# A two-layer graph kernel: adjacency rows loaded in quarters, one mask transpose issued three slots earlier

**Trace summary.** How to read it: one execution, slowest core, us unless ns; L and a number is a source line. 1 busy time by engine, 2 the same in 40 slices (tenths; PEclk the granted TensorE clock), 3 DMA queues, 4 the chain that set the end, 5 groups by cost and what they waited for, 6 DMA issues and landing times.

```text
span 541.8 us, 8042 instructions
## 1 busy us (share of the span) xinstructions
PE 494.4 (91%) x3086; PEld 304.3 (56%) x3086; DVE 439.4 (81%) x641; ACT 416.5 (77%) x338; POOL 46.4 (9%) x52
## 2 busy tenths in 40 slices
PE   7999889697979858989998999999998889999997
PEld 6743336364636424555564665565665456667786
DVE  6587979897989279989898999998979898865141
ACT  3579979797989659999898899998989889711000
POOL 3100000020202020202020002012020202000000
PEclk8999999799989998999998999999999999999999
DMA  8027629999999969999999999999999999996031
GB/s 304 8 91 300 117 40 169 227 180 224 210 221 197 214 117 236 212 220 199 231 200 235 197 224 197 244 207 219 237 203 231 199 216 201 201 196 185 1 117 39
DMA packets 283910, 101.10 MB, mean 187 GB/s; under 512 B 270656, under 2 KB 281040, under 8 KB 281312
## 3 DMA queue, kind: packets, MB, share of 16 engines
q1 hardware_dynamic: 283840, 100.59, 90.5%
q10 hardware_dynamic: 32, 0.01, 0.0%
HBM read 28.58 MB, written 4.10 MB: 60 GB/s over the span
## 4 chain that ended last, share of the span: by engine, by line
ACT 26%; PE 23%; DMA 20%; issue 15%; DVE 14%; SPq 2%; DVEq 0%; ACTq 0%
DMA probs_hi_t<-probs_hi 15%; ACT logits L510 9%; ACT probs_hi L526 7%; ACT logits L518 7%; PE ps_q L722 6%; DVE logits L1016 5%; PE ps_q L771 4%; DVE probs_lo L1025 3%; PE ps_q L731 3%; PE ps_leaky L771 3%; PE ps_q L710 3%; DMA x<-in_x 2%; SPq L318 1%; PE ps_leaky L632 1%; DMA probs_lo_t<-probs_lo 1%
## 5 line engine op out<-in xcount | busy, mean ns | idle before, releaser
L722 PE MATMUL ps_q<-h_w_split,probs_hi_t 128*128 128x512 f16 x1024 | 238.6, 387 | 29.9 <-DMA probs_hi_t<-probs_hi 28.4
L722 PEld LDWEIGHTS ps_q<-h_w_split,probs_hi_t 128*128 128x128 f16 x1024 | 100.4, 100 | 147.2 <-DMA probs_hi_t<-probs_hi 33.3
L1025 DVE SCALAR_TENSOR_TENSOR probs_lo<-logits,small,probs_hi 128x2048 f16<-128x2048 f32 x64 | 150.3, 2349 | 2.3 <-ACT probs_hi L526 1.3
L526 ACT ACTIVATE probs_hi<-logits,small 128x2048 f16<-128x2048 f32 x64 | 127.6, 1993 | 28.3 <-DMA probs_hi_t<-probs_hi 26.5
L1016 DVE CUSTOM_DVE_ANT_0 logits<-logits,adj_rows 128x2048 f32<-128x2048 f32 x64 | 146.1, 2283 | 0.2 <-DMA adj_rows<-in_adj 0.2
L518 ACT ACTIVATE logits<-logits,small 128x2048 f32<-128x2048 f32 x64 | 127.6, 1994 | 12.8 <-DVE small L1016 12.6
L731 PE MATMUL ps_q<-h_w_split,probs_lo_t 128*128 128x256 f16 x1024 | 124.0, 275 | 4.8 <-DMA probs_lo_t<-probs_lo 4.8
L510 ACT ACTIVATE logits<-dst_rows,src_bias 128x2048 f32<-128x2048 f32 x63 | 125.5, 1992 | 0.0
L731 PEld LDWEIGHTS ps_q<-h_w_split,probs_lo_t 128*128 128x128 f16 x1024 | 100.3, 99 | 30.6 <-DMA probs_lo_t<-probs_lo 5.3
L710 PE MATMUL ps_q<-w_split,h_split 128*128 128x512 f16 x192 | 43.3, 379 | 4.5 <-DVE h_w_split L1006 4.4
L418 POOL TENSOR_SCALAR small<-small 128x1 f32<-128x1 f32 x16 | 5.5, 346 | 382.5 <-DVE small L1052 382.5
(11 more groups left out here) (136 smaller groups left out, 309.9 us busy)
## 6 DMA issues: line engine op xcount, KB each, us to landing
adj_rows<-in_adj SPq DMA_DIRECT2D x16, 1024.0 KB, 6.4
dst_rows<-dst_scratch SPq DMA_DIRECT2D x4, 1024.0 KB, 5.6
x_all<-in_x SPq DMA_DIRECT2D x4, 512.0 KB, 6.6
x<-in_x SPq DMA_DIRECT2D x16, 128.0 KB, 2.8
out<-out_rows SPq DMA_DIRECT2D x16, 128.0 KB, 1.8
x_scratch<-x SPq DMA_DIRECT2D x15, 128.0 KB, 2.8
w_raw<-in_L_gnn_W SPq DMA_DIRECT2D x1, 1024.0 KB, 8.0
probs_hi_t<-probs_hi SPq DMA_TRANSPOSE x64, 4.8
```

The lines of the kernel that those rows point to most:

```text
L526: nc.scalar.activation(PA[:, h % 2, :], E[:, h, :], ACT.Copy, scale=rinv[:, h:h + 1])\
L722: last = nc.tensor.matmul(ACC[parity][:, :], TA[:, e, b, :], H[:, h, b, :], start=(h == 0 and b == 0), stop=False)
L1025: nc.vector.scalar_tensor_tensor(PB[:, h % 2, :], E[:, h, :], rinv[:, h:h + 1], PA[:, h % 2, :], ALU.mult, ALU.subtract).then_inc(probs_lo ...
```

**Timings so far.**

- median of 3 runs: 547.31 us (546.33 to 550.45)
- profiled execution, its own time: 543.79 us
- its span: 541.8 us, mean granted TensorE clock 0.978
- TensorE busy: 494.4 us (91%)
- VectorE busy: 439.4 us (81%)
- ScalarE busy: 416.5 us (77%)
- DMA queue of the loop: 90.5% of 16 engines' span, 100.59 MB
- adjacency load, issue to landing (median): 1024 KB, 6.4 us
- transpose of a high half, issue to landing (median): 4.8 us

**Task.**

```python
h = jnp.maximum(_layernorm(x), 0.0)
# layer 0: attention with 4 heads of 256
ht = (h @ W).reshape(N, 4, 256).transpose(1, 0, 2)
src = jnp.einsum('hnd,hd->hn', ht, a[:, :256, 0])
dst = jnp.einsum('hnd,hd->hn', ht, a[:, 256:, 0])
e = leaky_relu(src[:, :, None] + dst[:, None, :], 0.01) + adj[None]
att = softmax(e, axis=-1)
x = x + jnp.einsum('hij,hjd->hid', att, ht).mean(axis=0)
# layer 1: mean over neighbours
h = jnp.maximum(_layernorm(x), 0.0)
A = (adj != 0)
x = x + A @ (h @ W1 + b1) / A.sum(axis=0)[:, None]
```

**Modification.** Each adjacency load of 128 x 2048 elements becomes four loads of 128 x 512. For block `ib + 2` the whole load was issued in the second slot of block `ib`; now its first part is issued in the last slot of block `ib - 1` and the others in the first three slots of block `ib`. The waits of the load stand ahead of its first part. The semaphore counts follow: 16 per part, 64 per block. The first mask transpose moves from the last slot of the fourth block (`ib == 3`, `h == 3`) to its first slot.

```diff
-            sp.dma_start(ADJ[:, 0, :], adj[0:P, :]).then_inc(adj_in[0], 16)
+            for part in range(4):
+                sp.dma_start(ADJ[:, 0, BANK * part:BANK * (part + 1)],
+                             adj[0:P, BANK * part:BANK * (part + 1)]).then_inc(adj_in[0], 16)
...
-            def load_adj(ib, parity):
-
-                if ib == 1:
+            def load_adj(ib, parity, part):
+
+                c = slice(BANK * part, BANK * (part + 1))
+                if ib == 1 and part == 0:
                     sp.wait_ge(pieces_ready, 1)
-                else:
+                if past(ib, 2) and part == 0:
                     sp.wait_ge(logits_ready, 4 * ib - 4)
                     sp.wait_ge(mask_rows_ready, ib - 1)
-                sp.dma_start(ADJ[:, parity, :], adj[ib * P:(ib + 1) * P, :]).then_inc(adj_in[parity], 16)
+                sp.dma_start(ADJ[:, parity, c], adj[ib * P:(ib + 1) * P, c]).then_inc(adj_in[parity], 16)
...
-                if h == 1 and ib + 2 < NB:
-                    load_adj(ib + 2, parity)
+                if h < 3 and ib + 2 < NB:
+                    load_adj(ib + 2, parity, h + 1)
+                if h == 3 and ib + 3 < NB:
+                    load_adj(ib + 3, 1 - parity, 0)
                 if h == 2:
                     load_residual(ib)
-                if ib == 3 and h == 3:
+                if ib == 3 and h == 0:
                     transpose_mask(0, 4, PT)
...
-            load_adj(1, 1)
+            for part in range(4):
+                load_adj(1, 1, part)
             transpose_hi(0, 0)
             transpose_lo(0, 0)
             transpose_hi(1, 1)
             transpose_lo(1, 1)
+
+            load_adj(2, 0, 0)
...
             def mask_rows(b, parity):
-                vec.wait_ge(adj_in[parity], 8 * (b - parity) + 16)
+                vec.wait_ge(adj_in[parity], 64 * (b // 2 + 1))
...
             def logits(u, ib, h, parity):
                 if h == 0:
-                    vec.wait_ge(adj_in[parity], 8 * (ib - parity) + 16)
+                    vec.wait_ge(adj_in[parity], 64 * (ib // 2 + 1))
```

**Outcome.** Slower: a run takes 2.3% more time than it did.

The changed kernel took 558.38 us (median of 4 runs, 557.54 to 560.29) against 546.82 us for the kernel before: a ratio of 1.0232, 95% interval 1.0192 to 1.0272. It is 2.3% slower where 1.9% faster was forecast.

The account below looks back on a forecast made before the run. In the attention loop no single engine was the limit, with the DMA share at its ceiling; gaps behind the one DMA queue were left to win. 8 + 4 - 1.5, about 10.5 us less, gave 537 us, range 529 to 546.

Parts of the forecast that it names:

- spreading the burst: In the attention loop, quartering the adjacency load shortens the high transpose's 5.91 us behind a whole load; 4 us of 24 gained.
- A quarter per slot adds about 0.9 us to each slot, most of which fits: In the attention loop, each slot takes a quarter of the adjacency load's 3.4 us excess, mostly without delay.
- this way of ending slower: In the loop's queue, sixty small loads between transposes cost more than sixteen large ones: about 553 us; slower by over 1%, 0.08.
- a fifth taken as exposed: Of 68 us lost in the queue at 60 adjacency parts, a fifth would show in the time: 14 us.
- the gaps "in which ScalarE and TensorE both stand still behind the one DMA queue": Attention-loop waits left to win: 23.6 us on ScalarE and 24.2 us on TensorE, the same gaps seen twice.
- The mask term: Fourth block: issuing the mask transpose in the first slot removes VectorE's 13.0 us and ScalarE's 8.5 us idle; 8 us gained.
- The 1.5 us ahead of the loop: Ahead of the loop, block 2's first quarter makes the queue wait for the first mask row; 1 to 2 us lost.

**Why the prediction was wrong.**

The forecast was 537 us, by three terms: 8 us gained from the mask transpose, 4 us gained from spreading the burst, 1.5 us lost ahead of the loop. The kernel took 558.4 us instead of 546.8.

**The main cause: three further plain loads a block, set one to a slot among the transposes of a full DMA queue.** They add 42 loads in the loop. The adjacency half of the change cost 18 us, of which a longer wait ahead of the loop explains 2.6; the rest, an estimated 15 us, is left to these loads. Taking the mask half alone gave 0.990 of the time before; adding to it 42 loads of 1 KB each in the slots that had no adjacency load, with no other edit, gave 1.029, so 21 us for 42 KB, or 0.5 us for each load. The changed kernel is at 1.023 with 42 further loads, which move no bytes more than before, an estimated 0.37 us each. With the four parts issued back to back in the old slot, and none ahead of the loop, the ratio was 1.004: the split costs about 0.18 us a load, and the alternation with transposes most of the rest. Cutting the parts by rows, so that each row's piece stays 8 KB long, gave 1.014, 5 us less than the changed kernel (uncertain by 3): the pieces of 2 KB are a smaller part of the price.

**The failed step was "A quarter per slot adds about 0.9 us to each slot, most of which fits".** It priced a load by its bytes, a quarter of 3.4 us, and found room in a slot whose DMA share already read 1.12. The four high transposes of a block took 5.3 us once, behind the whole load, and 2.4 us three times before, and 3.2 us four times after: 12.5 against 12.8 us. The burst was cut into four, but the sum was not less, and the issues of three more loads a block, 0.92 us each, came on top, of which shorter low transposes gave 0.9 back. So the 4 us of gain did not come, and the 42 loads cost about 15 us instead. The prediction did name this way of ending slower, at about 553 us, but gave it 8%; that the DMA share was at its ceiling stood in its first paragraph, and the gain was booked in spite of it. Its price there, 14 us, came near the measured 15 by a fifth taken as exposed, which no row gave.

**That less burst means less waiting took a symptom for a cost.** The prediction wanted to win the gaps "in which ScalarE and TensorE both stand still behind the one DMA queue". With the change ScalarE's wait for the high transposes did fall, from 23.6 to 6.2 us, and VectorE's wait for the adjacency rose from 0.2 to 50.7 us. The waiting moved from one engine to the other, and the total did not shrink. Two runs show it. With the fourth part issued a slot earlier VectorE's wait went away, and the time was 1.021, as good as unchanged. With the unsplit load issued a slot later, VectorE waited 30.6 us for it, and the time was 0.991, the same as without that delay (0.990); as that load then stood beside another one, up to an estimated 4 us of lateness could hide in it.

**The mask term was right in mechanism and too large.** The 13.0 us stall went away; alone it brought 1.0% (0.6 to 1.4%), about 5 us, not 8. The prediction took ScalarE's 8.5 us idle as lost for good. The traces fit a queue that makes up part of such a pause: with the mask transpose alone moved, the high transpose of block 5's first unit was issued at 202.71 us instead of 207.51, but that of block 15's at 462.74 instead of 464.78. A lead of 4.8 us shrank to 2.0. These are single traces, and no run isolates it.

**The 1.5 us ahead of the loop was right in mechanism and too small.** The prediction said that block 2's first part, issued ahead of the loop, makes the queue wait for the first mask row. The row of the kernel before, and behind it those of the changed kernel:

```profile
82.45 1.90 SPq L312 DMA_TRANSPOSE probs_hi_t<-probs_hi  x1
```

```profile
86.32 0.34 SPq L309 DMA_DIRECT2D adj_rows<-in_adj  x1
86.75 3.04 SPq L315 DMA_TRANSPOSE probs_hi_t<-probs_hi  x1
```

Counted from the first unit's high transpose, the third unit's was issued 29.3 us later in all three kernels with this early part and 26.7 us later in all five without it, so 2.6 us. In the changed kernel the fifth unit's was 4.9 us behind the kernel with the mask transpose alone, so the delay was not made up by then. What it adds to the whole time was not measured by a run of its own.

The Trainium skill, "DMA: Bandwidth & Descriptors", section "Bandwidth", advises batching DMAs to 1 MiB or more and says that transfers under 64 KB are dominated by descriptors. The trace agrees in direction: 1 MB landed 6.4 us after its issue, a quarter of it took 4.2 us, and 1 KB 2.3 us. The cost to the kernel is another number, 0.5 us for each 1 KB load.

What stays open is what happens at the change between a plain load and a transpose, and whether the engines or the issuing set the pace. Between 112 and 455 us the queue's rows leave gaps of 23 us in all in the kernel before and 16 us in the changed one, so the issuing is nearly without a pause, while the engines have short stretches with little to move. In one place of the run with tiny loads the rate fell to 0 to 44 GB/s for about 0.75 us around such a load; in the changed kernel the rate over the loop fell as well, from 212 to 204 GB/s between 120 and 450 us, but not by more such holes: slices of 0.25 us under 60 GB/s went from 134 to 85 of 1320, while the tiny loads raised them from 108 to 148. So one picture doesn't serve for both.

**What to carry to other kernels.**

Where the DMA share stands at its ceiling through a stage, count DMAs as well as bytes: here a load moved by one slot changed nothing, and each further load between transposes cost 0.4 to 0.5 us, with 256 KB or with 1 KB. Don't read a wait for a DMA, or its place on the chain that ended last, as the cost of that DMA's lateness; move it a slot in each direction, and if the time stays, its lateness is not the cost. Judge the two halves of a combined edit apart: here one half gained 1.0% and the other hid it.

**What the runs showed of the hardware.**

- A plain load of 1 KB between two transposes in a full queue cost 0.5 us of the kernel's time (21 us for 42). Each further quarter of 256 KB in the changed kernel, where no bytes were added, cost an estimated 0.37 us (18 us less 2.6 ahead of the loop, for 42). The two are not clearly apart.
- Four 256 KB loads back to back in place of one of 1 MB cost 0.18 us for each further load.
- In the kernel before, a transpose of 512 KB right behind another held the queue for 2.4 us on the mean; in a stretch of transposes with 1 KB loads among them (334.25 to 336 us) the engines moved 213 to 221 GB/s. The Trainium skill, "Advanced Engine Details and Errata", section "X-Bar Transpose (TRN2)", expects 350 to 400 GB/s for DMA transposes on TRN2 and calls them as fast as regular DMAs. This case measured less, and the measurement decides: by it the eight transposes of a block alone take 19 of its 26 us.
